# Moving the accumulator copies to ScalarE and the split of the maxima to GpSimd in a four-layer attention kernel

**Profile.** One profiled execution on the slowest core, in us unless ns is written; L12 is line 12 of the kernel. 1 busy time (PEld: TensorE's weight loads), 2 busy tenths in 40 slices (PEclk: granted clock), 3 DMA queues, 4 the chain that ended last, 5 costly groups with the idle time before them and its releaser, 6 DMA issues.

```text
span 2502.1 us, 33769 instructions
## 1 busy us (share of the span) xinstructions
PE 2274.8 (91%) x12106; PEld 879.4 (35%) x12106; DVE 1823.8 (73%) x3556; ACT 1186.7 (47%) x1298; POOL 149.6 (6%) x121
## 2 busy tenths in 40 slices
PE   5678999998989999999988889849999999999898
PEld 3443333333332333333333344322333333332455
DVE  6479888887778888888877442658988988984222
ACT  2314555553435666666634412012666666668111
POOL 3330000000210000000000001020000000000000
PEclk8879999999999999999989855866999999999899
DMA  6855040502123004040102102035004004000100
GB/s 223 211 186 69 2 69 2 69 2 43 39 43 64 2 6 65 2 69 1 51 8 54 35 17 67 28 101 79 2 2 65 5 4 66 2 2 1 38 17 17
DMA packets 96644, 114.32 MB, mean 46 GB/s; under 512 B 11803, under 2 KB 80290, under 8 KB 96106
## 3 DMA queue, kind: packets, MB, share of 16 engines
q1 hardware_dynamic: 95722, 110.38, 20.9%
q0 software_dynamic: 768, 1.84, 0.3%
HBM read 69.39 MB, written 43.06 MB: 45 GB/s over the span
## 4 chain that ended last, share of the span: by engine, by line
PE 77%; DVE 16%; issue 3%; DMA 1%; ACT 1%; SPq 1%; POOL 1%; POOLq 0%; DVEq 0%; ACTq 0%
PE ps L1265 21%; PE ps L1245 18%; PE ps L1298 16%; DVE mxb L1686 7%; PE ps L1180 4%; PE ps L1412 3%; PE ps L1181 3%; PE ps L1421 2%; PE ps L1187 2%; PE ps L1363 1%; PE ps L1170 1%; PE ps L1275 1%; PE ps L1128 1%; PE ps L1136 1%; DMA scr_v<-arena 1%
## 5 line engine op out<-in xcount | busy, mean ns | idle before, releaser
L1686 DVE TENSOR_REDUCE mxb<-ps 128x1 f32<-128x512 f32 (+4 forms) x2304 | 1352.6, 646 | 137.6 <-PE ps L1245 116.8
L973 ACT ACTIVATE arena<-ps 128x1024 f32<-128x1024 f32 (+4 forms) x1152 | 1078.0, 986 | 781.7 <-PE ps L1298 646.0
L1245 PE MATMUL ps<-arena 96*128 96x512 bf16 (+2 forms) x2688 | 783.3, 347 | 82.1 <-DVE mxb L1686 57.9
L1298 PE MATMUL ps<-arena 99*128 99x512 bf16 (+3 forms) x2304 | 665.7, 374 | 6.3 <-DMA arena<-scr_m 5.7
L1265 PE MATMUL ps<-arena 128*32 128x512 f32 (+4 forms) x4608 | 600.3, 593 | 1.2 <-ACT arena L973 1.2
L1245 PEld LDWEIGHTS ps<-arena 96*128 96x128 bf16 x2688 | 216.5, 98 | 702.1 <-issue 592.2
L1298 PEld LDWEIGHTS ps<-arena 99*128 99x128 bf16 (+1 forms) x2304 | 217.3, 99 | 233.1 <-ACT arena L973 30.8
L1265 PEld LDWEIGHTS ps<-arena 128*32 128x32 f32 (+1 forms) x4608 | 91.0, 108 | 193.8 <-issue 171.2
L790 POOL TENSOR_TENSOR rs<-ve,mhalf 128x4 f32<-128x4 f32 x33 | 33.5, 1015 | 1364.1 <-DVE ve L1595 1223.4
L1412 PE MATMUL ps<-xT,arena 128*128 128x512 f32 x192 | 85.7, 607 | 1.2 <-ACT xT L914 1.2
L1714 DVE COPY accS<-ps 128x512 f32<-128x512 f32 x48 | 33.0, 688 | 39.2 <-PE ps L1265 37.9
(11 more groups left out here) (211 smaller groups left out, 1438.2 us busy)
## 6 DMA issues: line engine op xcount, KB each, us to landing
arena<-scr_k SPq DMA_DIRECT2D x72, 256.0 KB, 8.3
arena<-scr_q SPq DMA_DIRECT2D x60, 256.0 KB, 12.8
scr_v<-arena SPq DMA_DIRECT2D x12, 1024.0 KB, 5.4
arena<-scr_v SPq DMA_DIRECT2D x12, 1024.0 KB, 16.5
scr_k<-arena SPq DMA_DIRECT2D x36, 256.0 KB, 3.1
scr_q<-arena SPq DMA_DIRECT2D x36, 256.0 KB, 2.1
arena<-scr_q SPq DMA_DIRECT2D x48, 64.0 KB, 2.3
scr_m<-mparts SPq DMA_DIRECT2D x144, 4.0 KB, 1.4
```

What stands on the lines that cost most here:

```text
L973: act.activation(probs[2 * (s % 2) + pair][0:kn, :, c0:CH], ps[0:kn, 2 * pair:2 * pair + 2, c0:CH], ACT.Exp, scale=scales[plan.units[u][0] ...
L1245: mm = pe.matmul(ps[:, b, at:at + n], sq[0:QROWS, j, q0:q0 + P], sk[0:QROWS, j, kb * CH:kb * CH + n], start=True, stop=not masked)
L1298: mm = pe.matmul(ps[0:kn, j, c0:CH], sk[0:QROWS + 3, j, kt * P:kt * P + kn], sq[0:QROWS + 3, j, qc * CH + c0:qc * CH + CH], start=True, st ...
L1686: dve.tensor_reduce(dst, ps[:, b, 0:nj * n].rearrange("p (j n) -> p j n", j=nj), AX.X, ALU.max).then_inc(ring_free, 1)
```

**Timings so far.**

| | before |
|---|---|
| time, median of three runs | 2498.55 us |
| profiled execution, its own time | 2504.23 us |
| span of the profiled execution | 2502.1 us |
| TensorE busy | 2274.8 us (91%) |
| VectorE busy | 1823.8 us (73%) |
| ScalarE busy | 1186.7 us (47%) |
| GpSimd busy | 149.6 us (6%) |
| chain of work that ended last | TensorE 77%, VectorE 16%, issue 3% |

**Reference program.**

```python
scores = jnp.einsum('bhqd,bhkd->bhqk', Q, K)
if masked:
    scores = jnp.where(causal, -jnp.inf, scores)
att = jax.nn.softmax(scores / jnp.sqrt(jnp.asarray(sk, scores.dtype)), axis=-1)
out = jnp.einsum('bhqk,bhkd->bhqd', att, V)
...
x = x + jnp.tanh(g_xattn[0]) * _L0_xattn_ref(_layernorm(x, axis=-1), ctx_1024, ...)
x = x + jnp.tanh(g_ffn[0]) * _L0_ffn_ref(_layernorm(x, axis=-1), ...)
x = x + jnp.tanh(g_xattn[1]) * _L1_xattn_ref(_layernorm(x, axis=-1), ctx_1024, ctx_1024, ...)
x = x + jnp.tanh(g_ffn[1]) * _L1_ffn_ref(_layernorm(x, axis=-1), ...)
```

**Patch.** The copy of a finished accumulator bank to SBUF goes from VectorE to ScalarE. On VectorE it stood in the first step of the next unit, behind the second part of the step's tiles; on ScalarE it stands behind the two exponentials of that step. The negation of the maxima out of PSUM stays on VectorE; the four operations behind it, which split them into three bf16 parts, go to GpSimd, in the place that the plan gives them between its other pieces. The semaphores move with them: the copy is signalled by ScalarE, the split by GpSimd, and each step of the split by a semaphore of its own. ScalarE waits until the transposes of the unit two before have been done before it writes an accumulator copy, and the division of a unit waits for that of the unit before. The lists of signals change accordingly and are left out here.

```diff
@@ -820,6 +820,20 @@
                 pool.tensor_copy(HB[u][:, :, :], o_sb[:, ds(c * 8 + 4 * u, 4), :])\
                     .then_inc(sem(f"o_taken_{p}_{u}"), 1)
 
+            def split_max(run, u):
+
+                step, n = sem(f"max_step_{run}"), START + 3 * u
+                empty(pool, PLANS[run].ring, ("turn_max", u))
+                pool.wait_ge(sem(f"max_out_{run}"), START + u * 48)
+                pool.tensor_copy(mparts[:, 0, :], mneg[:, :]).then_inc(step, 1)
+                pool.wait_ge(step, n + 1)
+                pool.tensor_tensor(mres[:, :], mneg[:, :], mparts[:, 0, :], ALU.subtract).then_inc(step, 1)
+                pool.wait_ge(step, n + 2)
+                pool.tensor_copy(mparts[:, 1, :], mres[:, :]).then_inc(step, 1)
+                pool.wait_ge(step, n + 3)
+                pool.tensor_tensor(mparts[:, 2, :], mres[:, :], mparts[:, 1, :], ALU.subtract)\
+                    .then_inc(sem(f"max_split_{run}"), 1)
+
             plan = PLANS[1]
 
             def residual(c):
@@ -851,6 +865,8 @@
                     residual(item[1])
                 elif item[0] == "B1_q" and item[2] == 1:
                     split_q2(item[1])
+                elif item[0] == "turn_max":
+                    split_max(1, item[1])
                 else:
                     ask_rstd(item)
 
@@ -893,6 +909,9 @@
                 else:
                     ask_rstd(item)
 
+            for item in PLANS[2].order:
+                if item[0] == "turn_max":
+                    split_max(2, item[1])
             pool.wait_ge(sem("normed_2"), START + 1)
             with pool.Fori(0, NC // 2) as c:
                 for u in range(2):
@@ -965,6 +984,13 @@
             def attend(run):
                 scales = {1: float(S) ** -0.5, 2: float(CTX) ** -0.5, 3: float(D) ** -0.5}
                 plan = PLANS[run]
+
+                def take_acc(u):
+                    act.wait_ge(sem(f"pv_{run}"), START + (plan.start[1:] + [len(plan.steps)])[u])
+                    if u > 1:
+                        full(act, plan.ring, ("turn_acc", u - 2))
+                    act.activation(accS[:, u % 2, :], ps[:, ACC, :], ACT.Copy).then_inc(sem(f"acc_out_{run}"), 1)
+
                 for s, (u, kt, c0, kn, _) in enumerate(plan.steps):
                     for pair in range(2):
                         act.wait_ge(sem(f"scores_{run}"), START + 2 * s + pair + 1)
@@ -973,6 +999,9 @@
                         act.activation(probs[2 * (s % 2) + pair][0:kn, :, c0:CH],
                                        ps[0:kn, 2 * pair:2 * pair + 2, c0:CH], ACT.Exp,
                                        scale=scales[plan.units[u][0]]).then_inc(sem(f"exp_{run}"), 1)
+                    if kt == 0 and u > 0:
+                        take_acc(u - 1)
+                take_acc(len(plan.units) - 1)
 
             attend(1)
 
@@ -1696,26 +1725,14 @@
                 def split_max(ring, u):
 
                     b = full(dve, ring, ("turn_max", u))
-                    dve.wait_ge(sem(f"max_out_{run}"), START + u * 48)
                     dve.wait_ge(sem(f"max_split_{run}"), START + u)
                     dve.tensor_scalar(mneg[:, :], ps[0:QT, b, 0:P], -1.0, None, ALU.mult).then_inc(ring_free, 1)
-                    empty(dve, ring, ("turn_max", u))
-                    link(dve.tensor_copy(mparts[:, 0, :], mneg[:, :]))
-                    link(dve.tensor_tensor(mres[:, :], mneg[:, :], mparts[:, 0, :], ALU.subtract))
-                    link(dve.tensor_copy(mparts[:, 1, :], mres[:, :]))
-                    dve.tensor_tensor(mparts[:, 2, :], mres[:, :], mparts[:, 1, :], ALU.subtract)\
-                       .then_inc(sem(f"max_split_{run}"), 1)
-
-                ends = plan.start[1:] + [len(plan.steps)]
-
-                def take_acc(u):
-
-                    dve.wait_ge(sem(f"pv_{run}"), START + ends[u])
-                    dve.tensor_copy(accS[:, u % 2, :], ps[:, ACC, :]).then_inc(sem(f"acc_out_{run}"), 1)
 
                 def norm_acc(ring, u):
 
                     b = full(dve, ring, ("turn_acc", u))
+                    if u > 0:
+                        empty(dve, ring, ("turn_acc", u - 1))
                     _, g, qc = plan.units[u]
                     acc = ps[:, b, :].rearrange("p (r j d) -> p r j d", r=R, d=32)
                     rec4 = rec[:, :].rearrange("p (r j) -> p r j", r=R)
@@ -1738,10 +1755,7 @@
                 for s, (u, kt, _, _, _) in enumerate(plan.steps):
                     do(plan.where[s][0])
                     do(plan.where[s][1])
-                    if kt == 0 and u > 0:
-                        take_acc(u - 1)
                     do(plan.where[s][2])
-                take_acc(len(plan.units) - 1)
                 do(plan.tail)
 
                 dve.wait_ge(ring_free, START + len(ring.items))
```

More of the change, by code:

```diff
@@ L312 @@
     "scalar": ["proj_t", "part_mid", "tanh_done", "gates_out", "silu_sh", "silu_moe", "silu_3", "q3_mid", "ring_act_M"]
-    + [f"xT_{p}" for p in PASSES] + [f"exp_{r}" for r in RUNS],
+    + [f"xT_{p}" for p in PASSES] + [f"{n}_{r}" for n in ("exp", "acc_out") for r in RUNS],
     "vector": ["part_hi", "part_rest", "v_staged", "ln_var", "gate_in", "gate_diff", "onehot", "picked", "rows_new",
@@ L316 @@
                "q2_hi", "q3_hi", "added_0", "added_1", "down_done", "up_done", "fw_ready", "ring_free_M"]
-    + [f"{n}_{r}" for n in ("ring_free", "mx_ready", "max_split", "acc_out", "normed") for r in RUNS],
+    + [f"{n}_{r}" for n in ("ring_free", "mx_ready", "normed") for r in RUNS],
     "gpsimd": ["consts", "staging", "part_lo", "ln_rstd", "ctx_pad", "res_B1", "q2_mid", "q2_lo", "q3_lo", "o_taken_O3_0",
-               "o_taken_O3_1", "ones_made"],
+               "o_taken_O3_1", "ones_made"] + [f"{n}_{r}" for n in ("max_step", "max_split") for r in RUNS],
     "sync": [*(f"x_in_{t}" for t in range(NC)), "index_in", "bias_in", "weights_in", "weights_c", "later_in",
```

**Predicted.** The prediction took attention 3 as bound by TensorE and attentions 1 and 2 as changing between TensorE and VectorE; 2498.5 - 23 + 2 gave about 2477 us, 8 times in 10 between 2458 and 2494.

**Outcome.** Change in run time: -1.7%.

The kernel after takes 2459.03 us (median of four, 2456.88 to 2459.90) against 2500.62 us before on the same chip (median of four, one run more than in the table above): 0.9832 of it, with a 95% interval of 0.9813 to 0.9851, so 41.6 us less.

A forecast was written before the change was run, and what follows sets the result against it.

The forecast's parts named there:

- Direction: Whole kernel: faster by over 0.3% at chance 0.82, within 0.3% at 0.12, slower by over 0.3% at 0.06.
- mechanism: Moving copy and split frees VectorE 1.78 us a unit; time returns only where VectorE set the pace.
- The step that was mis-sized: Attentions 1 and 2: of about 57 us freed on VectorE, two fifths come back, about 23 us.
- run 2 (attention 3, 16 units) returns nothing: Attention 3: bound by TensorE, so about 28 us freed on VectorE should return nothing.
- 2 us for GpSimd's slower split: Heads of both stretches of attention: GpSimd's split may be a microsecond or so slower; 2 us charged.
- The way to a slower time that the forecast named: All 48 units: ScalarE's copy delays exponentials 0.6 us and TensorE stands still, about 2515 us; slower by over 0.3%: 0.06.

The follow-up runs named there:

- run 1: Not a follow-up: the kernel's stretch of attentions 1 and 2, 32 of 48 units; 1217.05 us before the change, 1187.59 us after.

**Why the prediction was right, and which size was off.**

The forecast was 2477 us, 21.5 us less than the kernel before; measured were 2459 us, 41.6 us less. Direction, range and mechanism held; one term was too small and one was missing. The time lies only 1 us inside the range of 2458 to 2494 us, because the missing term, about 10 us that go with the clock of another stage, came on top of the 30 us or so that the mechanism gave; by these alone it would be about 2469 us.

The main cause of the gain is VectorE's time in run 1 (attentions 1 and 2, 32 of the 48 units; below it is cut from the first unit's division to the last's). With the copies alone moved, run 1 fell from 1217.1 to 1210.6 us, with the split alone moved to 1193.9, with both to 1187.6. With both moved and VectorE kept busy with five operations of the same shapes for nothing, it took 1224.8 us and the whole was slower than before, by a factor of 1.004 (1.0022 to 1.0058). So it was not the earlier or the other place of the data that counted. Nor was it the clock: TensorE stood at half clock for 42 to 46 us of run 1 in two traces before and for 41 to 45 in two after.

The step that was mis-sized: of the 57 us that the 32 units of run 1 free on VectorE, two fifths were counted, 23 us. Measured were 29.5 us in one pair of traces and 27.9 in another, about half. With one part moved alone, the split gave back 23.2 us of its 35 (32 units of 1.09 us) and the copy 6.5 of its 22 (32 of 0.69 us), so an even share of both durations was wrong for each. A better size was to be read in the chain of waits of the kernel before. Counted piece by piece between 205 and 1432 us, after the result was known, the four operations of the split stood on it in 25 of the units, with 25.8 us in all, and the copy in 11, with 6.7 us: 32.5 us, against the 29.5 us measured, and close to what each part gave back. Why no more came back is seen in the second attention's units: twelve of them took 459.2 us before and 449.0 after, 37.4 us each, and the units of run 2, which TensorE paced from the start, take 37.5 before and 37.4 after. Their rows, before and after (length, then busy time of TensorE, its weight loads, VectorE, ScalarE and GpSimd):

```profile
792.76:1251.98 459.22, 450.16 (x2699) 141.91 (x2698) 408.19 (x731) 302.44 (x312) 0.00 (x0) 1.00 0.19 31
```

```profile
777.36:1226.35 448.99, 447.76 (x2699) 142.10 (x2698) 389.83 (x670) 308.94 (x324) 16.71 (x48) 1.00 0.19 31
```

TensorE idled for 9.1 us of these twelve units before and for 1.2 after: there TensorE has taken over.

That run 2 (attention 3, 16 units) returns nothing held nearly: 1.9 us of the 28 us freed. In the trace of before, TensorE was busy there for 545.05 of 547.38 us.

The forecast charged 2 us for GpSimd's slower split, at the heads of the runs. About 1.2 us are seen, in one place near the end of run 1: TensorE's wait for a unit's maxima was 5.6 to 5.7 us in the three traces with the split on VectorE and 6.9 to 7.1 us in the four with it on GpSimd. The split takes 1.62 us instead of 1.09, and GpSimd's 16x128 operations 279 and 418 ns against 215 and 280 to 286 ns on VectorE, but elsewhere the parts were needed later than that.

The way to a slower time that the forecast named, ScalarE's copies delaying the exponentials, did not come about: TensorE's waits for exponentials ahead of the value products are 1.2 us before and 1.2 after, and ScalarE still idles 726.6 us ahead of its exponentials.

The term that was missing is the stage between the two runs, which the forecast did not name and so took as fixed. It lasted 340.0 us in the first trace of before and 323.3 in the first of after, at a mean granted clock of 0.70 and 0.74. The same programs traced once more gave 330.3 us (0.72) and 333.9 us (0.71), so this difference is no fixed effect of the change. Over all seven traces the length rises with the time that the stage stood at half clock, from 167 us of it and 323.3 us in all to 206 and 340.0, whatever the kernel. Between traces with nearly the same clock the spans differ by 28.1 us; the sum of run 1 and run 2 differs by 29.8 us in that pair of traces and by 31.4 in the first pair. The other 10 us or so of the measured 41.6 fit the clock in that stage. By its times, the kernel after was in the shorter stage in all four of its first executions and in three of five later ones (2457.9 to 2460.8 us, the others 2467.8 and 2470.4). What stays open is how often: in 30 executions the kernel before never came below 2495.65 us, where the shorter stage would have put it at about 2488 (an estimate, 2504.2 less 16.75); with the copies alone moved, three executions lay at 2482 to 2484 us and three at 2493 to 2499. So the change may have a part in how often the clock stays up. No run here tells that from chance.

**What to carry to other kernels.**

An engine that is busy for 80% and named as releaser in short waits of the bottleneck can still set the pace in many places: small operations are worth moving from it to idle engines even where they are slower there, if nothing soon depends on them. Weigh each by the time it stands on the chain of waits, not by its length: here the pieces of the chain gave 25.8 and 6.7 us for the split and the copy, and 23.2 and 6.5 us came back. That is one kernel, and counted after the result. Before a gain of some ten microseconds is explained, cut both traces at the same events, trace each kernel twice, and look at the granted clock of the stage where the difference lies.

**What the runs showed of the hardware.**

VectorE and GpSimd can disturb each other on small SBUF operations. With VectorE repeating the split while GpSimd did its own, VectorE's second 16x128 conversion to bf16 went from 216 to 371 ns on average and the subtraction behind it from 286 to 372 ns; in the two units where GpSimd's split came later they took 214 and 280 ns. The reductions out of PSUM did not suffer: in twelve units of the second attention those of 128x512 take 683 ns on average both before and after, with GpSimd's split beside some of them, and the longest takes 693 ns in either. The Trainium skill, "Perfetto Trace Analysis", section "Optimizing Scalar/DVE Operations", warns that the two share a read port of SBUF, "so offloading operations between those two might not help". The lengthened operations of this case agree with the warning. Its doubt about the gain was not borne out here: with the split alone moved, the kernel took 0.9864 of the time before.

TensorE's clock in a stage where it waits often (busy for 262 of 323 us in the shorter trace after) is not a property of the program alone: in two executions of the same kernel after the same block of six matmuls took 1.68 us in one, at a granted clock of 1.00, and 3.15 us in the other, at 0.50 (pieces of their chains), and the stage 323.3 and 333.9 us.
